# Fillers on TensorE, moved row transposes, and another order of VectorE's work in a fused embedding, attention and expert kernel

## What was changed

Constants and positions: the second set of row transposes (`maxima_rows(1, ...)`) moves from group 1 of the second part to group 0; two fillers (matmuls into `psO` whose result is not used) follow the transposes of `h` in group 0, and one stands ahead of the second scores of group 1. At the start four fillers stand ahead of the first transposes of `h` and seven behind; the first four embedding slots of sequence 1 move behind the first period's value units. On VectorE the third normalisation of the sequence before becomes the first thing in a period, instead of following its second pair of units; one angle step moves a pair earlier in all periods but the first; the moments behind the residual, and the picks, run after both units of their pair instead of right behind their own unit.

```diff
@@ -135,8 +135,10 @@
 
 
 H_AT = 0
+FILLED_SCORES = (1, 1)
+FILLS_H = 2
 QK_STEPS = {2: 0, 3: 1, 5: 2}
-LATE_ROWS_AT = 1
+LATE_ROWS_AT = 0
 EMBED_AT = NPV - B_SLOTS
 
 
@@ -642,11 +644,14 @@
                     step(nc.vector.tensor_scalar(dst[:, :], dst[:, :], float(SEQ), None, ALU.add))
 
 
-                def picked():
+                def given():
 
                     p = filled_up(dve, i, tail_unit(j, i, 2))
                     nc.vector.tensor_copy(lg[:, :, :], p[:, 0, 0:TILES * E].rearrange("p (t e) -> p t e", e=E)
                                           ).then_inc(left[place(i, tail_unit(j, i, 2))[0]], 1)
+
+                def picked():
+
                     has_left(dve, i, tail_unit(j, i, 2))
                     dve.sem_inc(alone, 1)
                     for t in range(TILES):
@@ -695,15 +700,16 @@
                     after_step()
                     dve.sem_inc(z_in, 1)
 
-                return residual, spreads, normed, turned, scaled, picked, placed
+                return residual, spreads, normed, turned, scaled, given, picked, placed
 
             def attention(i, bt, nxt):
 
                 if not is_first(i):
-                    residual, spreads, normed, turned, scaled, picked, placed = tail(i - 1, i)
+                    residual, spreads, normed, turned, scaled, given, picked, placed = tail(i - 1, i)
+                    normalise(i - 1, QUADS - 1)
                 later, behind = [], []
                 for g, two, some in twos(i):
-                    coming, later = later, []
+                    coming, later, after = later, [], []
                     for kind, u in two:
                         if kind == "a":
                             j, t = u // TILES, u % TILES
@@ -713,21 +719,19 @@
                             nc.vector.tensor_reduce(mx[x][:, t, k:k + n + 1:n], p[:, :, :], AX.X, ALU.max, negate=True
                                                     ).then_inc(left[place(i, unit(i, ("a", u)))[0]], 1)
                         elif kind == "t":
-                            (residual, turned, picked, placed)[u]()
-                            if u == 0:
-                                spreads()
+                            (residual, turned, given, placed)[u]()
+                            if u == 0 or u == 2:
+                                after.append((spreads, None, picked)[u])
                             if u < 2:
                                 later.append((normed, scaled)[u])
-                    for part in coming:
+                    for part in after + coming:
                         part()
                     steps = behind + steps_made(g, some)
-                    now, behind = (steps[:1], steps[1:]) if g < 2 else (steps, [])
+                    now, behind = (steps[:1], steps[1:]) if g == 0 or g == 1 and is_first(i) else (steps, [])
                     for e in now:
                         which, step = step_of(bt, nxt, e + 1)
                         if which is not None:
                             angle(which, step)
-                    if g == 1 and not is_first(i):
-                        normalise(i - 1, QUADS - 1)
                 if bt is not None:
                     transposed(bt)
                     rest(bt, 0)
@@ -1223,6 +1227,11 @@
                                                 stop=(slot == SLOTS_F - 1), skip_group_check=True)
                 last.then_inc(feat_free, 1)
 
+
+            def idle(count):
+                for _ in range(count):
+                    nc.tensor.matmul(psO[:, 0:D], ident, wp[:, 0, :], start=True, stop=True)
+
             def pair_free(i, u):
                 p, n = place(i, u)
                 pe.wait_ge(left[p], n + 1)
@@ -1319,6 +1328,9 @@
                             first_pass(i, x)
                         else:
                             tail[x](i - 1, i)
+                    if g == 0 and is_first(i):
+                        for slot in range(B_SLOTS):
+                            embed(bt, slot)
                     if ("a", 19) in two:
                         has_left(pe, i, unit(i, ("a", TILES * EARLY - 2)))
                         has_left(pe, i, unit(i, ("a", TILES * EARLY - 1)))
@@ -1343,6 +1355,8 @@
                     if n == 2 * TILES:
                         pe.wait_ge(mrow_spread[1], 32 * (i + 1))
                     for s in range(2):
+                        if (n, s) == FILLED_SCORES and bt is not None:
+                            idle(1)
                         j = 2 * (n // TILES) + s
                         p = pair_free(i, b_unit(i, n, s))
                         for m in range(2):
@@ -1353,6 +1367,9 @@
                     if n == H_AT and bt is not None:
                         pe.wait_ge(h_in, bt + 1)
                         transposes(h, hraw, hT_full)
+                        if not is_first(i):
+                            pe.wait_ge(osb_in, i * QUADS)
+                        idle(FILLS_H)
                     if n in QK_STEPS and bt is not None:
                         products(bt, QK_STEPS[n])
                     if n == LATE_ROWS_AT:
@@ -1472,11 +1489,6 @@
                                 last = nc.tensor.matmul(p[:, m, jj * QCOLS:(jj + 1) * QCOLS], kx[at, 2 * q + jj, t * P:(t + 1) * P],
                                                         qx[at, 2 * q + jj, hf * QCOLS:(hf + 1) * QCOLS], start=True, stop=True)
                         last.then_inc(full, 1)
-
-
-                def idle(count):
-                    for _ in range(count):
-                        nc.tensor.matmul(psO[:, 0:D], ident, wp[:, 0, :], start=True, stop=True)
 
                 def turn(*half):
                     if half == (LAST - 1,):
@@ -1562,12 +1574,12 @@
             pe.wait_ge(parts_in, 1)
             pe.wait_ge(const_in, 16)
             pe.wait_ge(preset, PRESETS)
+            idle(4)
             pe.wait_ge(h_in, 1)
             transposes(h, hraw, hT_full)
+            idle(7)
             for g in range(QUADS):
                 products(0, g)
-            for slot in range(B_SLOTS):
-                embed(1, slot)
             attention(0, 1, 2)
             with pe.Fori(1, BATCHES - 2) as i:
                 attention(i, i + 1, i + 2)
```

## The computation

```python
def _L0_tok_ref(xyz, freq_bands, W):          # per sequence: 3*192 values x 6 bands x (sin, cos)
    xb = 2.0 * jnp.pi * xyz[..., None] * freq_bands
    feat = jnp.concatenate([jnp.sin(xb), jnp.cos(xb)], axis=-1).reshape(b, n, -1)
    return jnp.einsum('bnf,of->bno', feat, W)  # 6912 features -> 192
...
def _L0_attn_ref(x, w_qkv, b_qkv, w_proj, b_proj):   # 12 heads of 16
    qkv = x @ w_qkv.T + b_qkv
    ...
    attn = jax.nn.softmax(jnp.einsum('bhnd,bhmd->bhnm', q, k) * scale, axis=-1)
    out = jnp.einsum('bhnm,bhmd->bhnd', attn, v)
    return out @ w_proj.T + b_proj
...
h = _L0_tok_ref(x, ...)
h = _layernorm(h + _L0_attn_ref(h, ...))
h = _layernorm(h + _L0_ffn_ref(h, ...))   # router, top 2 of 8 experts, capacity 1280 rows each
```

## The kernel as it stood

| what | value |
|---|---|
| median of three runs | 1430.66 us |
| the profiled execution, time / span | 1430.32 us / 1428.5 us |
| TensorE busy (matmul) | 1327.4 us, 93% |
| VectorE busy | 917.8 us, 64% |
| ScalarE busy | 803.8 us, 56% |
| mean granted TensorE clock | 0.964 |
| share of the chain that ended last: TensorE / VectorE / ScalarE | 75% / 11% / 6% |

### Profiler output for the unedited kernel

The page is one execution under the profiler, slowest core; times in us unless marked ns, Lnnn a source line. Parts: engine busy times, 40 slices in busy tenths (PEclk is TensorE's granted clock), DMA queues, the critical chain, the costliest instruction groups (busy, mean ns, idle before and its releaser), DMA issues.

```text
span 1428.5 us, 24404 instructions
## 1 busy us (share of the span) xinstructions
PE 1327.4 (93%) x8638; PEld 1104.7 (77%) x8638; DVE 917.8 (64%) x1615; ACT 803.8 (56%) x1207; POOL 289.9 (20%) x326
## 2 busy tenths in 40 slices
PE   7989999999999999999999999998988999999990
PEld 7979848875885788488668847874568999999990
DVE  7336645863784587458548745856874677677764
ACT  6635475556547644664574475536354666666653
POOL 0000000130022004001300310033054344344344
PEclk9989989999999999999999999999898999999996
DMA  7722002011101201120121112003015555455336
GB/s 264 220 38 44 23 18 53 13 46 47 46 6 58 51 22 45 38 54 0 45 57 35 40 29 50 4 24 76 10 73 195 111 113 101 93 109 117 58 49 187
DMA packets 84818, 95.11 MB, mean 67 GB/s; under 512 B 24061, under 2 KB 67765, under 8 KB 83722
## 3 DMA queue, kind: packets, MB, share of 16 engines
q1 hardware_dynamic: 66378, 76.20, 19.0%
q0 software_dynamic: 15584, 15.81, 6.9%
q10 hardware_dynamic: 2784, 2.18, 0.5%
HBM read 46.21 MB, written 28.85 MB: 53 GB/s over the span
## 4 chain that ended last, share of the span: by engine, by line
PE 75%; DVE 11%; ACT 6%; issue 4%; DMA 1%; ACTq 1%; POOL 0%; DVEq 0%; POOLq 0%; SPq 0%
PE tokacc L1221 33%; PE psG L1905 13%; PE side L1337 4%; PE psY L1915 4%; ACT pr L1096 4%; PE pair L1309 3%; PE pair L1350 3%; PE tokacc L1282 3%; DVE mx L713 3%; PE psY L1919 2%; PE psT L1890 2%; PE pair L1243 2%; PE pair L1297 2%; DVE early L532 2%; DVE den L579 1%
## 5 line engine op out<-in xcount | busy, mean ns | idle before, releaser
L1221 PE MATMUL tokacc<-wk,early 128*128 128x192 f32 x3456 | 598.4, 331 | 11.9 <-ACT early L1031 10.4
L1221 PEld LDWEIGHTS tokacc<-wk,early 128*128 128x128 f32 x3456 | 561.7, 191 | 48.6 <-issue 34.5
L713 DVE TENSOR_REDUCE mx<-pair 128x2 f32<-128x1024 f32 x168 | 198.1, 1218 | 69.1 <-PE pair L1309 65.8
L1020 ACT ACTIVATE early<-early,fb 128x1024 int32<-128x1024 f32 x96 | 109.8, 1144 | 164.6 <-PE tokacc L1221 164.6
L1096 ACT ACTIVATE pr<-pair 128x1024 f32<-128x1024 f32 x168 | 161.4, 1045 | 67.8 <-PE pair L1350 67.7
L532 DVE SCALAR_TENSOR_TENSOR early<-early,fb 128x1024 f32<-128x1024 f32 x96 | 122.7, 1278 | 115.4 <-ACT early L1020 114.7
L1905 PE MATMUL psG<-zz,w13h 128*128 128x256 f32 x960 | 168.7, 283 | 0.0
L2163 POOL DMA_INDIRECT token_sums<-ysb,zin x80 | 130.3, 1629 | 180.9 <-DVE ysb L2073 134.9
L1031 ACT ACTIVATE early<-early 128x1024 f32<-128x1024 f32 x112 | 113.6, 1014 | 60.8 <-DVE early L549 60.7
L1905 PEld LDWEIGHTS psG<-zz,w13h 128*128 128x128 f32 x960 | 136.2, 189 | 0.0
L1905 PE MATMUL psG<-zz,w13l 128*128 128x256 f32 x640 | 128.0, 281 | 0.0
(11 more groups left out here) (259 smaller groups left out, 1677.3 us busy)
## 6 DMA issues: line engine op xcount, KB each, us to landing
early<-in_x SPq DMA_DIRECT2D x16, 512.0 KB, 3.7
slot_rows<-pr SPq DMA_DIRECT2D x4, 1940.0 KB, 21.4
zin<-slot_rows SPq DMA_DIRECT2D x40, 194.0 KB, 2.4
early<-in_w SPq DMA_DIRECT2D x4, 1536.0 KB, 7.0
w13r<-in_w SPq DMA_DIRECT2D x4, 1536.0 KB, 7.1
wk<-in_wtok SPq DMA_DIRECT2D x9, 576.0 KB, 9.7
qx<-high SPq DMA_DIRECT2D x156, 32.0 KB, 2.0
kx<-high SPq DMA_DIRECT2D x156, 32.0 KB, 2.0
```

The source lines that it names most:

```text
L713: nc.vector.tensor_reduce(mx[x][:, t, k:k + n + 1:n], p[:, :, :], AX.X, ALU.max, negate=True).then_inc(left[place(i, unit(i, ("a", u)))[0] ...
L1020: nc.scalar.activation(feat[:, a, :].bitcast(I32), xt[:, c:c + 2, :].rearrange("p c n -> p (c n)"), ACT.Copy, scale=fb[:, f:f + 1]).then_i ...
L1221: last = nc.tensor.matmul(tokacc[:, t, 0:D], feat[:, slot % RING_F, m * SEQ + t * P:m * SEQ + (t + 1) * P], wk[:, kt, :], start=(slot == 0 ...
```

## A guess before measuring

TensorE was taken to bound the changed stage, through its waits and half-clock work. Gains of 18.6, 16.7, 2 and 4.9 us sum to 42 us, giving 1389 us; 1391 us was said as something would stay, range 1382 to 1408 us.

## Measured

Run time went down by 2.8%.

The kernel takes 1391.43 us (median of four runs, 1388.58 to 1393.62) beside 1431.68 us before: a ratio of 0.9719, 95% interval 0.9688 to 0.9749. The profiled execution took 1389.71 us, its span is 1387.9 us (before: 1430.32 and 1428.5 us).

The account below looks back on a forecast made before the run.

Parts of the forecast that it names:

- The waits of the first part: First part of six periods: TensorE's waits of 1.73, 0.30 and 1.07 us for VectorE's maxima all go, 18.6 us.
- the start: Kernel's start: fillers cover waits, products run at full clock, values fill a third wait of 1.50 us; 4.9 us.
- The falls of the clock: Second part: covering its waits ends falls, 3.1 us in four middle periods and 4.3 us in the first; 16.7 us.
- the waits alone cause the falls: Second part: gaps behind the first scores cause the clock's falls; if fillers don't hold the clock, about 1407 us.
- The moved transposes: Second part: row transposes gone from the chain give some 0.3 us in each of seven periods, 2 us.
- slower case: Each period: early normalisation delays features, TensorE stalls 4 us or more, falls spread to every period; 1440 us, chance 0.02.

## Afterwards

### Why the prediction was right, and where it was wrong

The forecast was 1391 us, in 1382 to 1408 us; measured 1391.43 us. The total is this close partly by luck: two errors cancelled. The waits of the first part brought 22.8 us instead of 18.6 us, and the start 0.1 us instead of 4.9 us. A period is the work on one sequence; its second part runs from the second scores to the next embedding, its first part is what comes before; a second part in which the clock falls (25 us or more instead of 23.3 to 23.7 us) is said to fall.

**The main cause.** VectorE's new order brings most of the gain. With its old order put back and the rest of the change kept, the kernel took 1415.6 us instead of 1391.4 us, with the clock held: 24.2 us. With its new order and the new start, but no fillers and no moved transposes in the second part, the kernel took 1396.8 us, 34.3 us less than the kernel before (1431.1 us beside it), since most falls of the clock had gone too. In the traces TensorE no longer waits for VectorE's maxima in the first part of six periods: 3.86 us each in five and 3.5 us in the sixth, 22.8 us. VectorE before, its timeline; each L713 line reads the maxima, and TensorE waited for the first of them in the group:

```profile
497.22 3.35 DVE L579 RECIPROCAL den<-den 128x512 f32<-128x512 f32 x1
...
507.74 2.35 DVE L713 TENSOR_REDUCE mx<-pair 128x2 f32<-128x1024 f32 x2
...
514.21 1.14 DVE L610 BATCH_NORM_STATS2 stats<-r 128x6 f32<-128x192 f32 x4
...
515.80 3.46 DVE L713 TENSOR_REDUCE mx<-pair 128x2 f32<-128x1024 f32 x3
...
538.73 0.37 DVE L653 MAX8 mx<-lg 128x8 f32<-128x8 f32 x4 [0.16 <-DVE lg L648]
...
541.71 1.23 DVE L713 TENSOR_REDUCE mx<-pair 128x2 f32<-128x1024 f32 x1 [0.23 <-DVE run L669]
```

The last normalisation (4.8 us, L577 to L581) stood between two groups of maxima, and from 492.17 to 512.1 us VectorE waited for nothing; the projection, at 509.01 us, waited 1.73 us for the maximum that began at 507.74 us. The moments (L610) stood ahead of the maximum at 515.80 us (0.30 us of waiting), and the picks (from L653) ahead of that at 541.71 us (1.07 us). These pieces were only put back together, so what each is worth is read from the trace and not from a run.

**The size of that term.** The prediction added the recorded waits, 1.73 + 0.30 + 1.07 = 3.1 us a period, 18.6 us in all; 22.8 us were gained. A wait costs more than its recorded idle time, since that counts from the end of the last matmul, while the next could have been issued before this end. The pair that waited 0.30 us took 1.23 us from the first pair of instructions to the embedding behind, and takes 0.67 us now: 0.56 us for a recorded 0.30 us. That of 1.07 us took 2.01 us and takes 0.66 us: 1.35 us.

**The falls of the clock.** Said: five periods lose 3.1 to 4.3 us each because three waits behind the first scores let the clock fall to 1.2 GHz; fillers and moved transposes cover the waits: 16.7 us. The trace before has 16.5 us of such falls, and the trace after has none, so the size is right. With these waits covered, no second part fell in four traces (this kernel, VectorE's order put back, the start put back, the first scores' wait at the start filled): 24 of 24 took 23.3 or 23.4 us.

But the step that the waits alone cause the falls, so that without a held clock the time is about 1407 us, is wrong. With the fillers left out and the moved transposes kept the kernel took 1393.5 us; with the transposes back as well 1396.8 us, with one fall in six second parts, where the kernel before has five behind the same waits. So fillers and moved transposes are worth 15.5 us at VectorE's old order (1431.1 to 1415.6 us) but 5.4 us at the new one (1396.8 to 1391.4 us), and the terms of the sum overlap: either part of the change removes most of the falls.

Something besides the waits decides, and the runs with added fillers show that a small change of a period's length moves it. With the new order, the old second part and eleven fillers in a row in each first part the kernel took 1416.6 us, with twelve 1433.9 us, for 2.0 us of work. The reading that fits is that it matters where in time a wait lies, and that a period's length sets whether the next one meets the same place; the shorter period that VectorE's new order makes (122.7 us instead of 126.6 us) had mostly left it. This reading is inferred: no run moved a wait in time and left the period as long. The kernel before with nine fillers more in each period had two falls instead of five in the loop, which fits, but took 1451.5 us, since its last attention lost time.

The Trainium skill, page "TensorE: Matmul & The Clock Gate", section "What's actually happening", says that the window over which the clock gate watches TensorE is free-running and doesn't reset when a kernel starts. The traces fit this: in the two kernels with eleven and twelve fillers, the same instructions at 438.9 us, with waits equal to 0.01 us, had a granted clock of 1.00 and of 0.66 from 440 to 450 us.

**The moved transposes.** Said: 0.3 us in each of seven periods, 2 us. Measured 0.38 us in each of six at full clock (23.69 to 23.31 us), 2.3 us; with the transposes moved and no fillers the second parts without a fall took 23.3 us as well.

**The start.** Said: 4.9 us, from fillers around the first transposes, products at full clock and values in place of a wait. Measured 0.1 us at the start of the second part; with the start put back the kernel took 1392.4 us, and that second part began 0.7 us later. The step that failed is that whatever TensorE gains there arrives at the end. The first scores need queries and keys that SyncE's queue spreads by 24 transfers, one after another. Its timeline (first and last transfer) in the kernel after:

```profile
93.38 0.77 SPq L477 DMA_DIRECT2D qx<-high  x1
...
109.56 0.59 SPq L477 DMA_DIRECT2D kx<-low  x1
```

They are issued from 93.38 to 110.15 us, and the last lands some 2.8 us later; before, they were issued from 95.88 to 113.05 us, so by the same 2.8 us the last landed just ahead of the first scores at 116.07 us. TensorE reached the first scores 5.8 us earlier (110.2 us), but the start moved these transfers only 2.5 us forward. TensorE then waited 2.80 us for them, and the clock fell with that wait: 0.5 us on the first scores and 2.4 us on the embedding behind took back the rest. With that wait filled the clock held, and the second part of period 0 came 1.8 us sooner. The sum also had no term for the stretch behind the loop, which took 1.2 us more.

**What didn't happen.** The prediction's slower case was an early normalisation that holds the features back. It held nothing back: no wait of an embedding for its features came into the loop, and the time stayed far from the range's upper end, which stood for a clock that falls on.

### What to carry to other kernels

Move work of an engine out of the stretch where another engine waits for it and into its own idle time, and put short chains behind the result that the bottleneck needs; reckon a removed wait at its recorded idle time plus 0.25 us or so, as in this kernel. When TensorE's clock falls at the same spot of a loop, look at the loop's length as well as at the wait: fill the wait to be safe, and don't credit the filler with all falls that have gone, since a change of a few tenths of a microsecond in the period can remove or bring them, as one filler of 0.34 us did here. Before counting a gain ahead of a transfer, find when the last transfer lands and what TensorE will do while it waits.

### What the runs showed of the hardware that was not expected

- A fall of TensorE's clock behind waits of 0.24, 1.25 and 0.41 us is not certain: in the six traces in which these waits stand uncovered, it fell in 18 of 36 second parts, from one of six to six of six in a kernel.
- A twelfth 128x192 filler (0.34 us) beside eleven in each of six periods cost 17.3 us in all (1416.63 to 1433.90 us), and brought falls back: in the profiled executions the second parts of periods 2, 3, 4 and 6 fell instead of that of period 0.
- Falls often recur from period to period: 129.69 and 129.66 us apart in the kernel before, 129.67 us twice with twelve fillers. A second part 129.60 us behind a fall (before) and one 129.64 us behind (twelve fillers) did not fall.
- Even the kernel before varies with this: between 1420.62 and 1435.89 us over the runs here, with a mean granted clock of 0.973 and 0.964.
